# A rotary sum moved from VectorE to GpSimd, with its cosine product kept in SBUF instead of PSUM

## The diff under test

The cosine product goes to a new SBUF tile `rope_c`. The sum of both products leaves VectorE's step and becomes the first instruction of GpSimd's step. TensorE's next product into `ps_qk` waits for the cosine product (`ropec_ready`) instead of the sum (`rot_ready`), and so does the late transpose that reuses the bank.

```diff
+        rope_c = place("rope_c", [P, QK])
@@ gpsimd
             for step in range(NT + 6):
 
+                t = tiles(step, 3)
+                if t is not None:
+                    pool.wait_ge(ropec_ready, t + 1)
+                    pool.wait_ge(ropes_ready, t + 1)
+                    wait(pool, kv_ps, t - 2)
+                    wait(pool, qkT_ps, t - 2)
+                    pool.tensor_tensor(qk_rot[:, t % 3, :], rope_c[:], rope_s[:], ALU.add).then_inc(rot_ready, 1)
@@ tensor
                     pe.wait_ge(h_hi_ready, t + 1)
-                    wait(pe, rot_ready, t)
+                    wait(pe, ropec_ready, t)
                     qk_terms(t, 0, 2)
@@
                     if step >= FFN_LAG:
-                        pe.wait_ge(rot_ready, NT)
+                        pe.wait_ge(ropec_ready, NT)
@@ vector
-                t = tiles(step, 3)
-                if t is not None:
-                    dve.wait_ge(ropec_ready, t + 1)
-                    dve.wait_ge(ropes_ready, t + 1)
-                    wait(dve, kv_ps, t - 2)
-                    wait(dve, qkT_ps, t - 2)
-                    dve.tensor_tensor(qk_rot[:, t % 3, :], ps_qk[:, :], rope_s[:], ALU.add).then_inc(rot_ready, 1)
@@
                 if t is not None:
-                    dve.wait_ge(ropes_ready, t + 1)
                     turning = ps_qk[:, :].rearrange("p (h d) -> p h d", d=HD)
-                    dve.tensor_tensor(turning, turning, cos_sb[:, t % TPB].unsqueeze(1).broadcast_to((P, 2 * NH, HD)),
+                    dve.tensor_tensor(rope_c[:].rearrange("p (h d) -> p h d", d=HD), turning, cos_sb[:, t % TPB].unsqueeze(1).broadcast_to((P, 2 * NH, HD)),
                                       ALU.mult).then_inc(ropec_ready, 1)
```

## The program it belongs to

```python
q = silu(x @ Wq); k = silu(x @ Wk); v = x @ Wv     # 16 heads of 16, h is the normalised input
rope(t) = t * cos + concat([-t2, t1]) * sin        # t1, t2: the halves of a head
q = rope(q); k = rope(k)
energy = (q @ k.T) * tril
out = (energy @ v) * sigmoid(x @ Wg1 @ Wg2)
out = layernorm(out) * ln_w + ln_b
x = x + ga * (out @ Wo)
# then x + gb * ffn(layernorm(x) modulated)
```

## Where the time went without the edit

| | |
|---|---|
| median of 3 runs | 203.27 us (201.9 to 203.35) |
| the profiled execution's own time | 202.63 us |
| its span, slowest core | 200.8 us |
| TensorE matmul busy | 168.2 us (84%) |
| VectorE busy | 115.2 us (57%) |
| ScalarE busy | 87.5 us (44%) |
| GpSimd busy | 53.2 us (26%) |
| sums into `qk_rot` on VectorE | 8, 681 ns each (median) |
| mean granted TensorE clock | 0.964 of full speed |

### Profiler output for the unedited kernel

The page is one execution under the profiler, slowest core; times in us unless marked ns, Lnnn a source line. Parts: engine busy times, 40 slices in busy tenths (PEclk is TensorE's granted clock), DMA queues, the critical chain, the costliest instruction groups (busy, mean ns, idle before and its releaser), DMA issues.

```text
span 200.8 us, 4206 instructions; the slowest of 8 cores (197.9 to 200.8 us)
## 1 busy us (share of the span) xinstructions
PE 168.2 (84%) x1547; PEld 116.6 (58%) x1547; DVE 115.2 (57%) x393; ACT 87.5 (44%) x243; POOL 53.2 (26%) x85
## 2 busy tenths in 40 slices
PE   0235799969989898999999999999598989977891
PEld 0022287758768787888887878888333244333330
DVE  1362788899898989885525221700476027727732
ACT  2071374857868677678445464544200023110000
POOL 0231124487577576662422130000000000000000
PEclk9999999999999999999999999999969995799979
DMA  4987750000000000000000005999999950000003
GB/s 87 252 254 232 206 217 5 0 5 0 0 3 2 0 5 3 2 0 3 0 0 3 0 0 74 263 340 310 321 328 304 336 176 0 3 2 0 3 0 104
DMA packets 11523, 19.29 MB, mean 96 GB/s; under 512 B 1984, under 2 KB 8560, under 8 KB 11120
## 3 DMA queue, kind: packets, MB, share of 16 engines
q1 hardware_dynamic: 11360, 19.04, 31.3%
q10 hardware_dynamic: 144, 0.00, 0.0%
HBM read 18.51 MB, written 0.52 MB: 95 GB/s over the span
## 4 chain that ended last, share of the span: by engine, by line
PE 65%; DVE 14%; issue 7%; DMA 6%; SPq 3%; POOL 2%; ACT 1%; DVEq 0%
PE ps_f L761 28%; PE ps_o L761 12%; PE ps_t L761 6%; DMA wmod_sb<-wmod 6%; PE ps_s L761 6%; PE ps_qk L761 4%; PE ps_v L761 4%; DVE reached L1420 3%; PE ps_t L828 2%; DVE xh L1134 2%; DVE stats L1121 1%; PE ps_f L828 1%; POOL rstd L521 1%; DVE state L1340 1%; DVE flags L1444 1%
## 5 line engine op out<-in xcount | busy, mean ns | idle before, releaser
L624 ACT ACTIVATE ps_f<-ps_f 128x512 f32<-128x512 f32 x32 | 18.7, 586 | 22.4 <-PE ps_f L761 22.4
L761 PE MATMUL ps_f<-h_hi,pat_hi 128*128 128x512 f32 x64 | 25.6, 401 | 0.0
L761 PE MATMUL ps_f<-h_hi,pat_lo 128*128 128x512 f32 x64 | 25.0, 390 | 0.0
L761 PE MATMUL ps_f<-h_lo,pat_hi 128*128 128x512 f32 x64 | 25.0, 390 | 0.0
L761 PE MATMUL ps_t<-filler,ones_b 128*128 128x512 bf16 x62 | 23.2, 464 | 0.5 <-ACT pa L748 0.3
L521 POOL TENSOR_TENSOR rstd<-var_eps,nhalf 128x1 f32<-128x1 f32 x24 | 14.0, 590 | 32.4 <-DVE var_eps L1129 32.4
L761 PEld LDWEIGHTS ps_f<-reached,ones_b 128*128 128x128 bf16 x320 | 10.4, 99 | 18.8 <-DVE reached L1420 16.1
L761 PE MATMUL ps_f<-reached,ones_b 128*128 128x15 bf16 x320 | 12.3, 173 | 5.0 <-DVE reached L1420 4.8
L761 PEld LDWEIGHTS ps_f<-h_hi,pat_lo 128*128 128x128 f32 x64 | 12.0, 188 | 2.6
L761 PEld LDWEIGHTS ps_f<-h_hi,pat_hi 128*128 128x128 f32 x64 | 12.0, 188 | 2.4
L761 PEld LDWEIGHTS ps_f<-h_lo,pat_hi 128*128 128x128 f32 x64 | 12.0, 188 | 2.2
(11 more groups left out here) (206 smaller groups left out, 372.4 us busy)
## 6 DMA issues: line engine op xcount, KB each, us to landing
wp_sb<-wp_t SPq DMA_DIRECT2D x2, 4096.0 KB, 25.2
pat_raw<-pat_t SPq DMA_DIRECT2D x1, 2048.0 KB, 9.4
outpat_sb<-outpat SPq DMA_DIRECT2D x1, 2048.0 KB, 15.6
wmod_sb<-wmod SPq DMA_DIRECT2D x1, 1024.0 KB, 11.6
wout_sb<-wout_t SPq DMA_DIRECT2D x1, 1024.0 KB, 16.7
x_all<-x SPq DMA_DIRECT2D x1, 896.0 KB, 9.2
wmod_sb<-wmod SPq DMA_DIRECT2D x1, 512.0 KB, 6.5
pv_sb<-pv SPq DMA_DIRECT2D x1, 512.0 KB, 14.6
```

What stands on the lines that cost most here:

```text
L624: act.activation(ps_f[n % 2][:, :], ps_f[n % 2][:, :], ACT.Gelu, accum_out=acc[:, b, j, half:half + 1]).then_inc(gelu_done, 1)
L761: return pe.matmul(out_ap, lhsT, rhs, start=start, stop=stop, skip_group_check=True)
```

## Timing with the edit

The kernel now needs 1.1% more time.

| | before | after |
|---|---|---|
| median of 4 runs each, us | 203.31 (201.9 to 203.53) | 205.18 (204.12 to 205.84) |
| ratio after to before | | 1.0108, 95% interval 1.0058 to 1.0158 |
| span of the profiled slowest core, us | 200.8 | 203.7 |
| VectorE busy, us | 115.2 | 114.6 |
| GpSimd busy, us | 53.2 | 63.3 |

The change made the kernel about 1.1% slower, by 2.2 us (the interval is 1.2 to 3.2 us). VectorE lost eight sums of 0.68 us, that is 5.4 us, but its busy time fell by only 0.6 us: something else on it grew. Most of that is the cast of `h`: four of its eight instances took 1.1 us longer each, 4.4 us in all. GpSimd gained 10.1 us.

What follows compares the result with a forecast made beforehand. The prediction took the 9.4 us attention steps as bound by a loop through VectorE, TensorE and GpSimd, VectorE busy nearly all the time. Collision 2.5 us minus early gain 0.6 gave +1.9 us: 205.2 us, range 203.2 to 207.2.

Steps and rivals of the forecast that it cites:

- taking the sum off VectorE would mostly free idle time: Eight rotation steps: VectorE loses a 0.68 us sum, but after it waits for TensorE until 71.37 us anyway.
- the cast of `h` would be caught under GpSimd's sum: Rotation step: cast starts at 70.28 us under GpSimd's sum (70.25 to 71.58), ends near 71.73 instead of 70.56.
- The size, 0.5 us in five steps: Five steps with the whole set of work: held cast and 1.1 us later low parts cost 0.5 us each, 2.5 us.
- The gain of 0.6 us in the first rotation step: First rotation step: VectorE works on without a wait after its cast, so the removed sum gains 0.6 us once.
- The late low parts, put at 0.2 us a step: Strongest not-slower case: cast slips in before GpSimd's sum; later low parts cost about 0.2 us in five steps, 203.7 us.

## Afterwards

### Why the prediction was right

The kernel became 2.2 us slower because of one VectorE instruction, the cast of the normalised input `h` to its high part. It starts 0.03 to 0.12 us after the new sum on GpSimd, and was held until that sum was over: 1.35 to 1.38 us instead of 0.28 in four steps of each core. TensorE waits for this cast, and each of these steps grew by 0.43 to 0.61 us. The prediction named this collision, took its size near enough, and had the smaller terms off.

- **That taking the sum off VectorE would mostly free idle time** held. In the step where the cast was not held, the saving stood as 0.81 us of idle time in front of the attention output, against 0.21 us before.
- **That the cast of `h` would be caught under GpSimd's sum** held, and it is the main cause of the loss. In the changed kernel the cast took 1.38 us instead of 0.28, ended 0.16 us after the sum (that gap had been read before, from a cast caught under another GpSimd instruction), and TensorE started its next product 0.40 us later in the step. With this cast alone written in a form that GpSimd does not hold, and the sum left where it was, the kernel took 202.88 us against 203.08 before (ratio 0.9995, 0.9965 to 1.0026). With half the sum on GpSimd (0.73 us) the cast was held for a shorter time (0.83 us), ended before it was wanted, and the step was as long as before.
- **The size, 0.5 us in five steps,** was near, but its parts were off. Held were four casts and not five; the steps from tile 4 to 6 grew by 0.43 us, and the five steps in all by 0.54 + 0.20 + 0.43 + 0.43 + 0.61 = 2.21 us, where 2.5 was said. The 0.5 us was given without a working, though one could be had: the cast was forecast to end at 71.73 us, and TensorE of the kernel before took up the product at 71.31, which is 0.42 us.
- **The gain of 0.6 us in the first rotation step** was too large, and is the step of the prediction that failed: it said that VectorE works on there without a wait, but in the kernel before it already waits 0.73 us a little later in that step. From the cast of that step to the next cosine product it was 0.19 us, as the normalised input then waited 1.14 us for GpSimd's reciprocal root, which stands behind the low parts in GpSimd's order. Another 0.17 us came in the step after. The two errors almost cancel: +1.9 us was said for the sum, the trace shows 2.21 - 0.36 = +1.85 us, and the time 2.2 us (1.2 to 3.2). That the forecast of 205.2 us met the measured 205.18 so closely is in part luck.
- **The late low parts, put at 0.2 us a step** in the case in which the cast slips in before the sum, were sized well for that case: it came in one step of each core, where the sum took 1.45 us instead of 1.27, and that step grew by 0.20 us. In the kernel whose cast isn't held, and doesn't delay the sum either, the same step grew by 0.03 us and the other four by 0.06, 0.07, 0.03 and 0.25. TensorE's transpose of the gate was 0.41 us late in the step that grew by 0.07 us, so most of that lateness cost nothing.
- **Left out was that GpSimd's place in the step was part of the result.** Letting the sum wait for the cast freed the cast (0.28 us) and gave 206.34 us against 203.08 before, as then the sum, the low part of `z` and the gate's parts kept TensorE waiting for 0.56, 0.27 and 0.17 us.
- **Left out, too, was what the other half of the change would do alone.** With the cosine product in SBUF and the sum left on VectorE, the kernel took 205.85 us against 203.08 (ratio 1.0123, 1.0073 to 1.0172): the sum, now with two SBUF inputs, and GpSimd's subtractions held each other. So moving the sum back alone would not have mended the changed kernel; the product would have to go back to PSUM as well.

### What to carry to other kernels

Before work is moved from VectorE to GpSimd, list what VectorE does during the whole duration of the new GpSimd instruction, and reckon that every cast or scalar operation from SBUF to SBUF in it may end only when GpSimd does; the cost is what that makes late, not the busy time moved. Casts of 0.28 us took 1.38 here, and in the kernel before a normalisation took 0.95 us under a GpSimd subtraction and 0.37 clear of it. Moving an operand from PSUM to SBUF is not neutral either: a two-input VectorE instruction that ran freely beside GpSimd (0.68 us) and GpSimd then held each other here (1.24 and 1.17 us). If such a hold is on the path, a form of the same instruction that isn't held (the cast as a multiplication with row sums, 0.41 us in place of 0.28) can be cheaper than a new wait: the kernel with the one took 202.88 us and with the other 206.34, 3.5 us more.

### What the runs showed of the hardware that was not expected

- Which of two instructions that come due together gets in first isn't told by their recorded starts when these lie some hundredths of a microsecond apart, but falls the same way on all eight cores: a cast that started 0.03 to 0.05 us after GpSimd's sum was held in three steps (1.37 to 1.38 us) and let through in one, where it started 0.04 to 0.05 us after (0.28 us, the sum 1.45). In a fourth step it started 0.11 to 0.12 us after the sum and was held (1.35 to 1.36 us). What differs in the step that let it through, no run shows.
- A VectorE sum with two SBUF inputs was held by GpSimd for 0.56 us (1.24 instead of 0.68) and held GpSimd in turn (1.17 instead of 0.73).
- The cast written as a multiplication with row sums took 0.40 us beside a running GpSimd instruction and never more than 0.42 us in any step on any core; reading out the sums took 0.07 to 0.09 us more. By the Trainium skill, VectorE: DVE Perf Modes, section Mode 2×_2P, such a mode reads one tensor through both read ports; that the form that also writes its accumulator doesn't enter it is what the Trainium skill says under SBUF — State Buffer, section Who interferes with whom, and the trace agrees.
